# A two-layer graph network on one core: the order of the statements ahead of the first products, and the moments of the last input rows in pairs of tiles

## The diff under test

It reorders statements of all engines' programs ahead of the first support tiles and during the early ones. VectorE makes scale and shift of the first rows before it waits for the edges, takes the maximum of W0's row sums between the copies of the edge weights, and does the scans after the split of W0. TensorE transposes fields 0 and 1 after the first rows, field 2 after W0's power is ready, field 3 within support tile 0, and spreads the first scan at the end of support tile 0 and the second at the end of tile 1, both into the same pair of PSUM banks. ScalarE copies the fields out after the row sums of W0 and the first transposed rows. The last two groups of four input tiles become four groups of two, with moments at window quads 4, 6, 8 and 10 instead of 4 and 8, and scale and shift follow in the same quad. ScalarE makes its part of the split of W1 before it copies the tables out. The numbers of the semaphores' waits are adapted.

```diff
...
@@ -351,6 +352,10 @@
             pair, half = ((WIN, TP, AGG, WO)[f // 2], f % 2) if c == 0 else ((AGG, 0), (AGG, 1), (TP, 0))[f % 3]
             return pair[:, half * H:half * H + CW]
 
+        def field_bank(f):
+
+            return (AGG, WO, WIN, WO)[f]
+
         def out_pair(m):
             return WIN if m % 2 == 0 else WO
 
@@ -399,12 +404,13 @@
                     eng.snap(regs[2], min_val=0, max_val=MOST))
 
         SUMS_AT = [15 * q for q in range(QPT + 1)]
-        X_GROUPS = ((0, 2), (2, 2), (4, 4), (8, 4), (12, 4), (16, 4))
+        X_GROUPS = ((0, 2), (2, 2), (4, 4), (8, 4), (12, 2), (14, 2), (16, 2), (18, 2))
+        NG = len(X_GROUPS)
         X1_GROUPS = tuple((4 * g, 4) for g in range(4)) + ((16, 3),)
         STEP0 = 4
         W1_FROM = 4
         W1_AT = {t: (2 * (t - W1_FROM), 2 * (t - W1_FROM) + 1) for t in range(W1_FROM, W1_FROM + KD)}
-        MOMENTS_AT = {4: 4, 8: 5}
+        MOMENTS_AT = {4: 4, 6: 5, 8: 6, 10: 7}
         LATE_AT = {2: 6, 3: 7, 9: 8, 13: 9}
         ROW_AT, HOTS_AT, SELECT_AT, TABLE_AT = 5, 6, 9, 16
         OWN_AT = {7: (0, 0), 8: (0, 1), 10: (1, 0), 11: (1, 1), 12: (2, 0), 13: (2, 1), 14: (3, 0), 15: (3, 1)}
@@ -481,10 +487,12 @@
                     store_w1(g)
                 if w + STEP0 == W1_FROM + KD // 2 - 1:
                     load_x(4)
+                    load_x(5)
                 if w + STEP0 == max(W1_AT):
-                    load_x(5)
+                    load_x(6)
+                    load_x(7)
                     sp.wait_ge(pad_done, 1)
-                    sp.dma_start(h[0:LAST, T - 1, :], x[(T - 1) * P:N, :]).then_inc(x_in[6], 16)
+                    sp.dma_start(h[0:LAST, T - 1, :], x[(T - 1) * P:N, :]).then_inc(x_in[8], 16)
                 if w + STEP0 == TABLE_AT + 1:
                     sp.wait_ge(own_ready, len(OWN_AT))
                     sp.wait_ge(table_ready, 2)
...
@@ -806,6 +814,7 @@
 
             dve.sem_inc(x1_ready, X1_FROM)
             moments(0)
+            scale_shift(0)
             dve.wait_ge(edges_in, 96)
 
             nc.vector.tensor_reduce(top[0:EP, 0:1], w_n, AX.X, ALU.max, apply_absolute_value=True).then_inc(top_ready, 1)
@@ -822,7 +831,6 @@
             chain(nc.vector.tensor_scalar(hi_f, tmp_i, 0.5, None, ALU.mult))
             chain(nc.vector.scalar_tensor_tensor(field[0], dst_f, 0.5 * KB, hi_f, ALU.mult, ALU.add))
             nc.vector.scalar_tensor_tensor(field[1], hi_f, float(-SB), src_f, ALU.mult, ALU.add).then_inc(fields_ready, 1)
-            scale_shift(0)
             dve.wait_ge(top_tp, 1)
             nc.vector.tensor_reduce(top[0:1, 1:2], bank[0][0:1, 0:EP], AX.X, ALU.max).then_inc(top_row, 1)
 
@@ -837,44 +845,42 @@
             chain(nc.vector.tensor_scalar(wscale[:, 2:3], wscale[:, 2:3], W_UP, None, ALU.mult))
             chain(nc.vector.tensor_scalar(wscale[:, 3:4], wscale[:, 1:2], 0.5 / (W_UP * A_DOWN), None, ALU.mult))
 
+            def powers(source, a, n):
+
+                val, low, inv = (sc[:, 4 * j + a:4 * j + a + n].bitcast(i32) for j in range(3))
+                chain(nc.vector.tensor_scalar(sc[:, a:a + n], source, 2.0 ** -100, None, ALU.max))
+                chain(nc.vector.tensor_scalar(low, val, EXP, None, ALU.bitwise_and))
+                chain(nc.vector.tensor_scalar(inv, low, EXP, None, ALU.bitwise_xor))
+
+            low = sc[:, 4:8]
+            scale_of = sc[:, 12:16]
+            unscale = sc[:, 16:18]
+
             chain(nc.vector.tensor_scalar(w_s, w_n, wscale[0:EP, 2:3], None, ALU.mult))
             chain(nc.vector.tensor_copy(w_hi, w_s))
+            dve.wait_ge(w0_summed, KD)
+            nc.vector.tensor_reduce(top[:, 4:5], w_sums[:, 0, :], AX.X, ALU.max).then_inc(top_ready, 1)
             chain(nc.vector.tensor_copy(field[2], w_hi))
             chain(nc.vector.tensor_tensor(w_s, w_s, field[2], ALU.subtract))
+            dve.wait_ge(top_tp, 2)
+            nc.vector.tensor_reduce(top[0:1, 7:8], bank[0][0:1, 0:P], AX.X, ALU.max).then_inc(top_row, 1)
             chain(nc.vector.tensor_copy(w_lo, w_s))
             nc.vector.tensor_copy(field[3], w_lo).then_inc(fields_ready, 1)
-
-
+            dve.wait_ge(top_all, 2)
+            powers(bank[1][:, 0:1], 2, 1)
+            nc.vector.tensor_scalar(scale_of[:, 2:3], sc[:, 10:11], 2.0 ** 13, None, ALU.mult).then_inc(w_pow, 1)
+            chain(nc.vector.tensor_scalar(unscale[:, 0:1], low[:, 2:3], wscale[:, 3:4], 1.0 / SUP_UP, ALU.mult, ALU.mult))
+            moments(1)
+            for k in range(KD):
+                dve.wait_ge(w0_hi, k + 1)
+                nc.vector.scalar_tensor_tensor(wmat[:, 1, k, :], w_nat[:, k, :], scale_of[:, 2:3], wmat[:, 0, k, :],
+                                               ALU.mult, ALU.subtract).then_inc(w0_lo, 1)
+                if k == 3:
+                    scale_shift(1)
             dve.wait_ge(rows_in, 32)
             up, down = rows[:, 0:NCH], rows[:, NCH:2 * NCH][:, ::-1]
             nc.vector.tensor_tensor_scan(scans[:, 0:NCH], up, up, -1.0, ALU.max, ALU.max).then_inc(scans_ready, 1)
             nc.vector.tensor_tensor_scan(scans[:, NCH:2 * NCH], down, down, 1e9, ALU.min, ALU.min).then_inc(scans_ready, 1)
-
-            def powers(source, a, n):
-
-                val, low, inv = (sc[:, 4 * j + a:4 * j + a + n].bitcast(i32) for j in range(3))
-                chain(nc.vector.tensor_scalar(sc[:, a:a + n], source, 2.0 ** -100, None, ALU.max))
-                chain(nc.vector.tensor_scalar(low, val, EXP, None, ALU.bitwise_and))
-                chain(nc.vector.tensor_scalar(inv, low, EXP, None, ALU.bitwise_xor))
-
-            low = sc[:, 4:8]
-            scale_of = sc[:, 12:16]
-            unscale = sc[:, 16:18]
-
-            moments(1)
-            dve.wait_ge(w0_summed, KD)
-            nc.vector.tensor_reduce(top[:, 4:5], w_sums[:, 0, :], AX.X, ALU.max).then_inc(top_ready, 1)
-            dve.wait_ge(top_tp, 2)
-            nc.vector.tensor_reduce(top[0:1, 7:8], WO[0:1, 640:640 + P], AX.X, ALU.max).then_inc(top_row, 1)
-            dve.wait_ge(top_all, 2)
-            powers(WO[:, 1000:1001], 2, 1)
-            scale_shift(1)
-            nc.vector.tensor_scalar(scale_of[:, 2:3], sc[:, 10:11], 2.0 ** 13, None, ALU.mult).then_inc(w_pow, 1)
-            chain(nc.vector.tensor_scalar(unscale[:, 0:1], low[:, 2:3], wscale[:, 3:4], 1.0 / SUP_UP, ALU.mult, ALU.mult))
-            for k in range(KD):
-                dve.wait_ge(w0_hi, k + 1)
-                nc.vector.scalar_tensor_tensor(wmat[:, 1, k, :], w_nat[:, k, :], scale_of[:, 2:3], wmat[:, 0, k, :],
-                                               ALU.mult, ALU.subtract).then_inc(w0_lo, 1)
 
             def sup_left(t):
                 dve.wait_ge(sup_hi, t + 1)
@@ -884,10 +890,10 @@
                                                          hpart(t, 0)[:, at], ALU.mult, ALU.subtract)
                 ins.then_inc(sup_ready, 1)
 
+            moments(2)
             dve.wait_ge(const_done, CONSTS)
-            dve.wait_ge(bcast_ready, 2)
+            dve.wait_ge(bcast_ready, 1)
             dve.wait_ge(field_tp, F)
-            dve.wait_ge(starts_ready, 1)
             first, after = wsmall[:, 6 * NB:7 * NB], wsmall[:, 5 * NB:6 * NB]
             below, above = wsmall[:, 2 * NB:3 * NB], wsmall[:, 3 * NB:4 * NB]
             covered = wsmall[:, 7 * NB:8 * NB]
@@ -895,8 +901,10 @@
             for k in range(NB):
                 chain(nc.vector.tensor_scalar(junk, WIN[:, 0:NCH], first[:, k:k + 1], 0.0, ALU.is_lt, ALU.add,
                                               accum_out=below[:, k:k + 1]))
+            dve.sem_inc(below_ready, 1)
             sup_left(0)
-            moments(2)
+            scale_shift(2)
+            dve.wait_ge(starts_ready, 1)
             for k in range(NB):
                 chain(nc.vector.tensor_scalar(junk, starts, after[:, k:k + 1], 0.0, ALU.is_ge, ALU.add,
                                               accum_out=above[:, k:k + 1]))
@@ -908,7 +916,6 @@
             chain(nc.vector.tensor_scalar(above, above, -1.0, float(NCH), ALU.mult, ALU.add))
             chain(nc.vector.tensor_tensor(above, above, covered, ALU.add))
             nc.vector.tensor_scalar(lo_n[:, 1, :], above, 0.0, None, ALU.max).then_inc(ranges_ready, 2)
-            scale_shift(2)
             sup_left(1)
 
             tab = wtab.rearrange("o (v a) -> o a v", a=4)
@@ -937,9 +944,9 @@
             nc.vector.tensor_copy(tab[:, 1, VA:NW], n_row[:, VA:NW]).then_inc(dve_step, 1)
             steps[0] += 1
 
-            moments(3)
             for t in range(2, STEP0 - 1):
                 sup_left(t)
+            moments(3)
             scale_shift(3)
             dve.wait_ge(w1_summed, KD)
             nc.vector.tensor_reduce(top[:, 3:4], w_sums[:, 1, :], AX.X, ALU.max).then_inc(top_ready, 1)
@@ -1045,8 +1052,6 @@
             def support_share(w):
                 if w in MOMENTS_AT:
                     moments(MOMENTS_AT[w])
-                if w - 1 in MOMENTS_AT:
```

(111 more changed lines are left out.)

## What the kernel has to compute

```python
h = jnp.maximum(_layernorm(x, axis=-1), 0.0)
# layer 0: support = h @ W0; out[dst] += support[src] * edge_weight
x = x + _L0_gnn_ref(h, L0_gnn_W, edge_weight, src, dst)
h = jnp.maximum(_layernorm(x, axis=-1), 0.0)
# layer 1: edge counts instead of weights, self edges added, norm = deg^-0.5[row] * deg^-0.5[col]
x = x + _L1_gnn_ref(h, edge_index, L1_gnn_W, L1_gnn_b)
```

## Baseline

| | |
|---|---|
| time before, median of 3 | 1544.22 us (1544.18 to 1545.24) |
| the profiled execution's own time / its span | 1542.43 us / 1540.7 us |
| TensorE (PE) busy | 1459.9 us, 95% |
| VectorE (DVE) busy | 947.6 us, 62% |
| ScalarE (ACT) busy | 441.2 us, 29% |
| GpSimd (POOL) busy | 280.6 us, 18% |
| chain that ended last | PE 81%, DVE 8%, issue 4%, DMA 3%, ACT 3% |
| first support product on PE | at 45.14 us |
| PE busy in 125 to 190 us | 63.95 of 65 us |

### Profiler output for the unedited kernel

The page is one execution under the profiler, slowest core; times in us unless marked ns, Lnnn a source line. Parts: engine busy times, 40 slices in busy tenths (PEclk is TensorE's granted clock), DMA queues, the critical chain, the costliest instruction groups (busy, mean ns, idle before and its releaser), DMA issues.

```text
span 1540.7 us, 24639 instructions
## 1 busy us (share of the span) xinstructions
PE 1459.9 (95%) x7584; PEld 771.3 (50%) x7585; DVE 947.6 (62%) x1726; ACT 441.2 (29%) x867; POOL 280.6 (18%) x560
## 2 busy tenths in 40 slices
PE   2898979998999999999999999998999999999999
PEld 2454545554555555445445454445546546446445
DVE  6787666475777865656556552898366365455442
ACT  5554445442222222222222221543003002012000
POOL 3132322341332332223222220010000000000000
PEclk9999999999999999999999999999999999999999
DMA  8201313134667788788778886942404304305002
GB/s 297 110 1 48 104 39 102 27 61 100 145 143 164 156 175 179 164 168 176 175 161 181 166 178 142 359 103 95 147 1 133 109 1 136 105 1 161 27 1 80
DMA packets 414318, 185.62 MB, mean 120 GB/s; under 512 B 379592, under 2 KB 396508, under 8 KB 414184
## 3 DMA queue, kind: packets, MB, share of 16 engines
q1 hardware_dynamic: 329704, 157.82, 40.6%
q10 hardware_dynamic: 84480, 26.22, 6.9%
HBM read 76.45 MB, written 77.11 MB: 100 GB/s over the span
## 4 chain that ended last, share of the span: by engine, by line
PE 81%; DVE 8%; issue 4%; DMA 3%; ACT 3%; DVEq 1%; SPq 1%; POOL 0%; ACTq 0%; POOLq 0%
PE pair L1693 27%; PE pair L1788 22%; PE pair L1844 12%; PE pair L1584 10%; PE pair L1596 7%; PE pair L1567 1%; PE pair L1648 1%; DVE slots L970 1%; DMA wstage<-c_scratch 1%; DMA h<-x_scratch 1%; DVE slots L973 1%; DVE stats L790 1%; DMA h<-in_x 1%; DVE negbase L1289 1%; DVE slots L974 1%
## 5 line engine op out<-in xcount | busy, mean ns | idle before, releaser
L1693 PE MATMUL pair<-h,area 128*128 128x512 f16 x2400 | 546.8, 381 | 2.2 <-issue 2.1
L1693 PEld LDWEIGHTS pair<-h,area 128*128 128x128 f16 x2400 | 235.1, 98 | 258.0 <-issue 10.5
L1788 PE MATMUL pair<-area,h 128*128 128x500 f16 x1600 | 339.1, 374 | 0.9 <-DVE h L1223 0.9
L1788 PEld LDWEIGHTS pair<-area,h 128*128 128x128 f16 x1600 | 155.5, 97 | 183.6 <-issue 1.8
L720 POOL TENSOR_TENSOR deg_acc<-deg_acc,area 128x320 f32<-128x320 f32 x160 | 143.3, 896 | 400.7 <-ACT area L1352 400.7
L1844 PE MATMUL pair<-wmat,area 128*125 128x512 f16 x960 | 210.9, 381 | 3.5 <-DVE xt L1310 3.5
L1350 ACT ACTIVATE area<-pair 128x320 f32<-128x320 f32 x160 | 70.0, 438 | 451.4 <-PE pair L1596 444.9
L1596 PE MATMUL pair<-slots 128*128 128x240 f16 x1124 | 148.6, 270 | 36.7 <-DVE slots L974 20.2
L1844 PEld LDWEIGHTS pair<-wmat,area 128*125 128x125 f16 x960 | 131.3, 137 | 80.2 <-DVE xt L1310 3.9
L1596 PEld LDWEIGHTS pair<-slots 128*128 128x128 f16 x1124 | 109.7, 99 | 87.3 <-DVE slots L974 32.0
L1033 DVE SCALAR_TENSOR_TENSOR area<-pair,area 128x320 f16<-128x320 f32 x160 | 78.1, 488 | 119.9 <-ACT area L1352 119.0
(11 more groups left out here) (246 smaller groups left out, 1198.2 us busy)
## 6 DMA issues: line engine op xcount, KB each, us to landing
c_scratch<-area ACTq DMA_DIRECT2D x160, 160.0 KB, 2.8
a_scratch<-area SPq DMA_DIRECT2D x320, 80.0 KB, 2.4
xt<-in_x SPq DMA_DIRECT2D x19, 512.0 KB, 4.0
x_scratch<-xt SPq DMA_DIRECT2D x19, 512.0 KB, 3.4
xt<-x_scratch SPq DMA_DIRECT2D x20, 448.0 KB
out_x<-xt SPq DMA_DIRECT2D x19, 448.0 KB
wstage<-c_scratch SPq DMA_DIRECT2D x17, 500.0 KB, 4.2
slots<-c_scratch SPq DMA_DIRECT2D x17, 500.0 KB, 4.7
```

The source lines that it names most:

```text
L1693: last = pe.matmul(sum_pair(e)[:, half * H:(half + 1) * H], wts(e)[:, q, k, :], hpart(k, r)[:, half * H:(half + 1) * H], start=k == q == r ...
L1788: ins = pe.matmul(sums_of(c, f), hpart(k, q)[:, f * P:(f + 1) * P], counts, start=first and q == 0, stop=last and q == 1, skip_group_check ...
```

## Timing with the edit

The edit saved 1.6% of the run time.

The changed kernel takes 1519.64 us (median of 4, 1518.77 to 1522.1) against 1544.2 us: ratio 0.9844, 95% interval 0.9829 to 0.9860, or 24.6 us less. The profiled execution took 1518.77 us, with a span of 1517.0 us.

What follows compares the result with a forecast made beforehand. TensorE was taken to set the time, nearly always busy once the support products run. Net 7 us from the start plus 3.5 us from the holes gave 10.5 us, so 1533.7 us, range 1528.5 to 1540.

Steps and rivals of the forecast that it cites:

- both places: Where time can be won on TensorE: before the first product, net 7 us, and in later holes, 3.5 us.
- The first product starts 13 us earlier: Start: with the first rows' shift made at about 10 us, the first support product starts some 13 us earlier.
- TensorE gives back 5.9 us of that lead: Behind the start: scan products, 4.57 us, and one field, 1.30 us, move there, leaving net 7 us.
- The holes give 3.5 us: TensorE's later idle stretches: moments two tiles at a time and ScalarE's split ahead of the tables save 3.5 us together.
- the first hole: Behind VectorE's 4.84 us moments of four tiles, TensorE idles 3.7 of 6 us; two tiles at a time halve it.
- The second hole: Next hole, TensorE idle 4.5 of 12 us; ScalarE's split ahead of the tables frees VectorE about 2 us earlier.
- The second scan, spread only at the end of tile 1: Strongest opposite case: first one-hots come later than TensorE reaches tile 4; early gain lost, 3 us more, 1547 us.
- The large hole of the extra windows: Between 110 and 125 us, TensorE's large hole, of extra windows, stays.

Runs made afterwards that it cites:

- the early part alone: Changed kernel with the last rows' moments in two groups of four, scale and shift in the next quad, ScalarE's tables ahead of its split: 1529.96 us, ratio 0.9917.
- the 1516.8 us one: Changed kernel with only one more register operation wherever a loaded count is waited for, holding it at zero or above: 1516.75 us, ratio to before 0.9832.

## Review

### Why the prediction was wrong

The change made the kernel 24.6 us faster, 1544.2 to 1519.6 us; the forecast was faster, 1533.7 us with 1528.5 as its lower end. Direction and both places were right, both sizes were too small, and the larger miss was in the holes, the stretches in which TensorE stands idle between its products.

**Main cause.** Two things, and each is worth more beside the other. One is the earlier start: TensorE is 12.1 us ahead at its first one-hots. The other is the order of two statements on ScalarE, its split of W1 ahead of its copy of the window tables. With that swap undone the changed kernel took 1534.6 us against 1516.8, and its first product of the dense stage came 13.8 us later; the kernel before with that swap alone took 1529.1 us against 1543.2, and the same product came 9.3 us earlier. The kernel with the early part alone took 1530.0 us against 1542.9, and the product came 7.6 us earlier. (All these kernels, the 1516.8 us one included, also hold each loaded count at zero or above, which by itself changed nothing that can be seen.) The moments in pairs are a small part at most: with two groups of four put back the changed kernel took 1519.7 us, within the spread of the 1516.8 us kernel, and its first dense product came 2.3 us later.

**The first product starts 13 us earlier: right.** It went from 45.14 to 31.18 us, 13.96 us. Nearly half of it hangs on scale and shift of the first rows, made ahead of the edge work: put back behind the edges in the changed kernel, the first product fell back by 6.5 us, from 30.9 to 37.4 us, and the time rose to 1526.3 us. VectorE then stood 3.91 us at the maximum of W0's row sums, so the edge work did not hide the loss. The other 7.4 us belong to the rest of the early reordering, the scans and fields moved behind the start among it; its statements were not tried one by one.

**TensorE gives back 5.9 us of that lead, for the scans and the field moved behind the start: wrong by 4.0 us.** It gave back 1.85 us, from a lead of 13.96 us at the first product to 12.11 us at the first one-hots. The 4.57 us of scan products and 1.30 us of a field were read where TensorE ran slowly. Twelve products of support then took 5.28 us, 0.44 us each, and later they take 2.75 us, 0.23 us each: the two levels of the clock, 1.2 and 2.4 GHz. Moved between support products, the two scans took 1.33 us each and the field 0.70 us, 2.5 us less in all. The rest is again the clock: the first twelve products took 4.25 us instead of 5.28, and the transposes of the second tile 1.06 us instead of 1.51. The Trainium skill, page "TensorE: Matmul & The Clock Gate", Part 1, says that "the default state is throttled, and activity releases the throttle"; this trace agrees, with 0.44 against 0.23 us for one product, and by that rule work moved behind the first products is cheaper than it was in front of them.

**The holes give 3.5 us: wrong, and the step that cost most.** The lead grew by 12.7 us between tile 5 and the dense stage. The forecast halved the first hole (3.7 us of idle time in quad 4), as half the moments were left in it, and counted 2 us for the second, from the swap on ScalarE as work moved out of VectorE's way. But VectorE's order in a quad is one-hots, split of W1, moments, window tables, next one-hots. The split waited for ScalarE, ScalarE stood in front of it at the table copy, and TensorE makes those tables late in the tile. So VectorE stood 31.7 us in six waits for ScalarE's split between 120 and 270 us, and 6.95 us of this lay directly in front of the 4.84 us of moments in quad 4. With the split first the waits for it are 3.3 us, and the moments fill time in which VectorE had stood still. The wait for the tables remains, but it comes after the moments: 0.54 us in quad 4. The wait and the work behind it were in series and became parallel, and the whole hole of quad 4 went, not half. It goes with four tiles of moments in the quad as well, so the pairs are not what closes it. The forecast read the busy time of the hole and not what ended VectorE's idle time ahead of it.

The second hole was two waits of TensorE, 1.43 and 3.12 us. The swap alone removed the first and left 3.10 us of the other. That one is lengthened by something that no term of the forecast named: a VectorE instruction on its way took 2.25 us instead of 0.32 while GpSimd ran a subtraction of its own (see the last section). With the swap alone it is another instruction, 2.41 us instead of 0.48. With swap and early start together the subtraction starts just as the last one-hot instruction is under way and does not lengthen it, and the wait is 1.06 us. This is a gain that the two parts make only together; nothing in the change aims at it.

**Each hole costs more than its idle time.** The holes that disappeared between 125 and 360 us sum to 1.05 + 3.77 + 0.50 + 1.43 + 3.12 + 0.89 = 10.8 us, and one of 1.06 us is new. That leaves 9.7 of the 12.7 us. Behind the hole at 201 us eight one-hot products took 1.67 us instead of 0.99, and the stretch from 201.2 to 204.0 us shows a granted clock of 0.53:

```profile
201.20:204.00 2.80, 2.30 (x12) 1.45 (x13) 2.80 (x7) 2.71 (x4) 0.00 (x0) 0.53 0.35 63
```

With the products behind the hole at 222 us that is 3.0 us of slow products, of which the changed kernel pays 1.0 us elsewhere: its first twelve products of tile 5 took 5.16 us instead of 4.18. About 1 us of the 12.7 stays open. In the changed kernel the stretches between 125 and 330 us all show 1.00.

**The second scan, spread only at the end of tile 1, could have held up the first one-hots: it did not.** TensorE's wait in front of the first one-hots of tile 4 was 0.86 us before and after; tables and ranges moved forward with the rest. The large hole of the extra windows behind them stayed, as forecast (5.21 us of wait before, 4.48 us after).

**Why the parts seem to add up.** By the medians the start alone gives 12.9 us and the swap alone 14.0 us, 26.9 us together against 24.6 us. That near match is in part luck. The lead over the kernel before, in us, at two places of one profiled execution and at the end by the medians:

| | first one-hots | first dense product | median |
|---|---|---|---|
| start alone | 12.1 | 7.6 | 12.9 |
| swap alone | 0.9 | 9.3 | 14.0 |
| all but the pairs | 11.2 | 22.4 | 23.2 |
| all | 12.3 | 24.7 | 26.1 |
| all but the swap | 11.9 | 10.9 | 8.3 |
| all but the early scale and shift | 4.9 | 16.9 | 16.9 |

At the first dense product the two parts alone sum to 16.9 us, and together they give 22.4 us without the pairs. With the start alone 4.5 us of the lead are lost on the way, mostly to the lower clock behind the holes, and with the swap alone the wait of 3.10 us stays; together the clock stays up and the wait falls to 1.06 us. What the single parts lack there they regain later, in code that is the same in all of them. The dense stage and what follows, for the kernel with the start alone and then for the one with everything:

```profile
353.90:970.00 616.10, 601.94 (x3168) 308.85 (x3166) 392.21 (x795) 171.28 (x453) 166.88 (x334) 1.00 0.78 170
970.00:1527.00 557.00, 550.20 (x2602) 290.81 (x2600) 313.04 (x434) 98.34 (x150) 12.41 (x20) 1.00 0.28 89
```

```profile
336.80:955.40 618.60, 604.42 (x3167) 308.14 (x3166) 397.70 (x796) 170.99 (x453) 167.89 (x334) 0.99 0.76 170
955.40:1515.00 559.60, 553.00 (x2602) 292.05 (x2600) 313.16 (x433) 98.63 (x150) 12.37 (x20) 0.99 0.28 88
```

From the first dense product to the end the two took 1174.0 and 1179.2 us, 5.2 us apart. From that product on the records of the granted clock hold 6.8 us at the lower level in the one and 17.1 us in the other, and half of the difference is 5.1 us. The same holds for the swap alone and the kernel before: 1174.0 and 1179.2 us, with 6.8 and 17.1 us at the lower level. One of these stretches, in the kernel with everything:

```profile
597.40:600.80 3.40, 3.40 (x10) 1.16 (x9) 2.90 (x6) 0.44 (x2) 0.86 (x1) 0.50 0.81 177
```

TensorE had waited 1.68 and 0.46 us just before it; in the kernel with the start alone it waits 2.06 and 0.45 us at 612 us, and the clock stays up. So the clock came down more often in some kernels, this is shown; why it did there and not in the others is not. Some 5 us of each single part's 12.9 and 14.0 us therefore, by the profiled executions, belong to no statement of the change, and of the 17.8 us that undoing the swap costs, 13.8 are there at the first dense product.

### What to carry to other kernels

Where an engine's program has a wait and, behind it, work that does not need what is waited for, look for the statement on the other engine that delays the release: moving that one can be worth as much as the shorter of the wait and the work, wherever the work stands behind the wait. Here two swapped lines on ScalarE brought the first dense product forward by 9.3 us in the kernel before and by 13.8 us in the changed one, and scale and shift ahead of the edge work by 7.8 us. Price work by the clock at the place where it will run, and when two parts of a change act at different times, read the lead over the old trace at three or four landmarks before crediting either: here the final times alone hid that each part needs the other.

### What the hardware showed

The stretch table prints a granted clock of 1.00 from 45 to 50 us of the kernel before, where a product of support takes 0.44 us against 0.23 us later; read the duration of one product beside that column near a start.

```profile
45.00:50.00 5.00, 4.86 (x12) 1.76 (x13) 5.00 (x5) 5.00 (x6) 0.00 (x0) 1.00 0.00 0
```

In these traces a VectorE instruction with two inputs in SBUF that starts within GpSimd's subtraction of f32 rows ends only behind it. In the kernel before, at the hole of 222 us:

```profile
217.86 2.12 POOL L674 TENSOR_TENSOR agg_s<-h,agg_s 128x1024 f16<-128x1024 f32 x1 [9.09 <-ACT agg_s L1386]
217.91 2.25 DVE L1036 TENSOR_TENSOR area<-area 128x320 f16<-128x320 f16 x1
```

The same instruction took 0.32 us elsewhere. In the kernel with the swap alone it was the last multiplication of a one-hot step, 2.41 us instead of 0.48, and the wait of 3.10 us ends with it:

```profile
211.49 2.33 POOL L675 TENSOR_TENSOR agg_s<-h,agg_s 128x1024 f16<-128x1024 f32 x1 [7.22 <-ACT agg_s L1389]
211.76 2.41 DVE L975 TENSOR_TENSOR slots<-slots,fbuf 128x640 f16<-128x640 f16 x1
...
214.23 1.78 PE L1599 MATMUL pair<-slots 128*128 128x240 f16 x8 [3.10 <-DVE slots L975]
```

In the changed kernel the subtraction starts 0.01 us after that multiplication, which keeps its 0.48 us, and the next VectorE instruction, with one of its inputs in PSUM, runs through the subtraction at its usual length:

```profile
199.59 0.48 DVE L981 TENSOR_TENSOR slots<-slots,fbuf 128x640 f16<-128x640 f16 x1
199.60 2.46 POOL L682 TENSOR_TENSOR agg_s<-h,agg_s 128x1024 f16<-128x1024 f32 x1 [7.77 <-ACT agg_s L1393]
200.00 1.28 DVE L889 SCALAR_TENSOR_TENSOR h<-pair,h 128x512 f16<-128x512 f32 x2
```

The Trainium skill, page "GPSIMD Engine Reference", section Specifications, says that the SBUF interfaces are shared with VectorE and that instructions with two SBUF inputs contend; the trace agrees, with 2.25 against 0.32 us and 2.41 against 0.48 us. A reordering can move such a collision onto or off the critical path, as here.
